# Batching the norm statistics of a Q/K projection by four, and moving the softmax bias ahead of the V pass

**Trace summary.** How to read it: one execution, slowest core, us unless ns; L and a number is a source line. 1 busy time by engine, 2 the same in 40 slices (tenths; PEclk the granted TensorE clock), 3 DMA queues, 4 the chain that set the end, 5 groups by cost and what they waited for, 6 DMA issues and landing times.

```text
span 4234.7 us, 40409 instructions; the slowest of 8 cores (4209.9 to 4234.7 us)
## 1 busy us (share of the span) xinstructions
PE 2876.8 (68%) x12324; PEld 864.1 (20%) x12324; DVE 1531.8 (36%) x2032; ACT 2382.1 (56%) x2515; POOL 107.7 (3%) x201
## 2 busy tenths in 40 slices
PE   0355555978777777777777777777777773357575
PEld 0111112322122112212212212212212220123232
DVE  3444445322223232323332323232332234264655
ACT  3300000188787878878878878878878881012121
POOL 1000000000000000000000000000000001000000
PEclk9999997999999999999999999999999996688888
DMA  7411012300001010010010010010001002524241
GB/s 180 128 40 35 25 40 44 77 3 9 19 13 29 15 37 20 24 30 27 16 39 16 27 31 24 21 37 15 29 15 37 15 24 76 91 50 100 50 100 60
DMA packets 173286, 176.75 MB, mean 42 GB/s; under 512 B 112656, under 2 KB 137232, under 8 KB 173088
## 3 DMA queue, kind: packets, MB, share of 16 engines
q1 hardware_dynamic: 145792, 100.71, 10.0%
q0 software_dynamic: 22688, 65.07, 6.0%
q10 hardware_dynamic: 4608, 8.39, 0.5%
HBM read 96.49 MB, written 67.14 MB: 39 GB/s over the span
## 4 chain that ended last, share of the span: by engine, by line
PE 39%; ACT 28%; DVE 14%; issue 9%; SPq 4%; DMA 3%; DVEq 2%; ACTq 1%; POOL 0%; POOLq 0%
ACT exp_sb L831 27%; PE ps_o L821 15%; PE ps_sc L757 9%; PE ps_sc L334 6%; SPq L997 4%; PE ps_sc L454 3%; PE ps_bcj L874 2%; PE ps_w L610 2%; DVEq L44 2%; DVE sqb_sb L298 1%; DVE stage L863 1%; PE ps_w L304 1%; DVE qstage L346 1%; DVE kT_sb L361 1%; DVE xrT_sb L1027 1%
## 5 line engine op out<-in xcount | busy, mean ns | idle before, releaser
L831 ACT ACTIVATE exp_sb<-ps_sc,bias_cols 128x1024 bf16<-128x1024 f32 x2048 | 2181.4, 1111 | 484.2 <-PE ps_sc L757 480.4
L821 PE MATMUL ps_o<-exp_sb,v_sb 128*65 128x512 bf16 x3968 | 1198.7, 383 | 494.6 <-ACT exp_sb L831 415.6
L757 PE MATMUL ps_sc<-qtc_sb,kT_sb 64*128 64x512 bf16 x4096 | 809.3, 393 | 0.6 <-DVE bias_cols L510 0.6
L858 DVE COPY stage<-ps_o 65x512 f32<-65x512 f32 x128 | 82.2, 681 | 1586.1 <-PE ps_o L844 1586.1
L821 PEld LDWEIGHTS ps_o<-exp_sb,v_sb 128*65 128x65 bf16 x3968 | 282.9, 109 | 1046.5 <-issue 1040.3
L863 DVE RECIPROCAL stage<-stage 1x512 f32<-1x512 f32 x128 | 419.5, 3315 | 6.5 <-issue 0.9
L492 ACT ACTIVATE nmag_sb<-prod_sb 1x8 f32<-1x8 f32 x1 | 0.2, 208 | 670.5 <-DVE prod_sb L488 670.5
L757 PEld LDWEIGHTS ps_sc<-qtc_sb,kT_sb 64*128 64x128 bf16 x4096 | 196.0, 93 | 863.0 <-issue 863.0
L1116 PE MATMUL ps_wo<-wvt_sb,kact_sb 128*128 128x512 bf16 x512 | 131.1, 418 | 141.2 <-DVE gg_sb L1134 128.9
L1056 PE MATMUL ps_wo<-wrt_sb,xrT_sb 128*128 128x512 bf16 x512 | 124.8, 404 | 126.4 <-DVE xkT_sb L1036 86.8
L304 PE MATMUL ps_w<-sqb_sb,ones128b 128*1 128x512 bf16 x128 | 48.4, 378 | 214.6 <-DVE sqb_sb L298 214.6
(11 more groups left out here) (107 smaller groups left out, 1534.6 us busy)
## 6 DMA issues: line engine op xcount, KB each, us to landing
x_sb<-x SPq DMA_DIRECT2D x64, 512.0 KB, 5.0
x_h<-x1r_sb POOLq DMA_DIRECT2D x32, 512.0 KB, 3.0
x1c_sb<-x_h POOLq DMA_DIRECT2D x8, 2048.0 KB, 18.4
out<-ob_sb SPq DMA_DIRECT2D x8, 2048.0 KB, 10.3
xa_h<-xa_sb ACTq DMA_DIRECT2D x32, 256.0 KB, 4.6
qt_h<-qstage POOLq DMA_DIRECT2D x64, 128.0 KB, 2.2
qtc_sb<-qt_h SPq DMA_DIRECT2D x16, 512.0 KB, 4.1
attn_h<-attnb SPq DMA_DIRECT2D x128, 64.0 KB, 2.2
```

The costliest lines, as they stand in the source:

```text
L757: e.matmul(ps_sc[:, (bp + r2) * 512:(bp + r2 + 1) * 512], kT_sb[lo:lo + 64, pj * S + kt * 128: pj * S + (kt + 1) * 128], qtc_sb[lo:lo + 64 ...
L821: e.matmul(ps_o[r2][0:65, :], v_sb[:, (kt - 1) * HW + hh * 65: (kt - 1) * HW + hh * 65 + 65], exp_sb[:, (bpo + r2) * 512:(bpo + r2 + 1) * ...
L831: e.activation(exp_sb[:, bp * 512:(bp + 2) * 512], ps_sc[:, bp * 512:(bp + 2) * 512], AF.Exp, bias=bias_cols[:, pj:pj + 1], scale=0.125),
```

**Starting point.**

| what | value |
|---|---|
| time, median of 3 runs (lowest to highest) | 4232.31 us (4226.98 to 4307.52) |
| the profiled execution: its time, and its span | 4236.47 us, 4234.7 us |
| busy: TensorE matmul / VectorE / ScalarE | 2876.8 / 1531.8 / 2382.1 us |
| L334, Q/K projection matmuls, x1024 | 124.6 + 122.9 us busy |
| L304, sum of squares, x128 | 48.4 us busy, 378 ns each; idle before it 214.6 us, put down to the squaring of L298 |
| L308, largest sum, x128 | 86.9 us busy, 679 ns each |
| Q/K pass, first to last projection matmul | 153.2 to 653.8 us |
| granted TensorE clock, 200 to 600 us | 1.00 |

**Computes.**

```python
def attn(x, g, b, Wq, Wk, Wv, Wo):          # S=4096, D=1024, 16 heads of 64
    x = layernorm(x) * g + b
    q, k, v = heads(x @ Wq), heads(x @ Wk), heads(x @ Wv)
    w = softmax(q @ k.T / 8)                # any constant may be subtracted per head
    return heads_joined(w @ v) @ Wo
x = x + layernorm(attn(layernorm(x), ...))
x = x + layernorm(ffn(layernorm(x), ...))   # token mix, sigmoid gate, squared relu
```

**Change tried.**

`emit_norm` no longer acts on each tile; it collects four and then does the four squarings (into one buffer of four tiles), the four matmuls (into four PSUM banks) and the four maxima, with one wait between each kind of work. The first squaring waits for the copy by one drain per four tiles, where there had been one per tile. The chain that makes `bias_cols` is moved, with its instructions, from the end of the V pass to the end of the Q/K pass; its 16 reductions and eight broadcasts are kept. The load of the V weights and the filling of `v_sb` with ones stand behind it in program order. The first attention matmul now waits for the copies of the V pass by itself.

```diff
-        def emit_norm(idx_qm, src_ap):
-            ph.op("vector", lambda e, a=src_ap: e.tensor_mul(sqb_sb[:], a, a), inc=s_v)
-            sq_chk = s_v.n
-            ph.wait("tensor", s_v, sq_chk)
-            if norm_red_chk:
-                ph.wait("tensor", s_v, norm_red_chk[-1])
-            ph.op("tensor", lambda e:
-                  e.matmul(ps_w3[0:1, 0:512], ones128b[:], sqb_sb[:], start=True, stop=True),
-                  inc=s_t)
-            ph.wait("vector", s_t)
-            ph.op("vector", lambda e, i=idx_qm:
-                  e.reduce_max(qm_sb[0:1, i:i + 1], ps_w3[0:1, 0:512], axis=AX.X), inc=s_v)
-            norm_red_chk.append(s_v.n)
+        norm_banks = [ps_w3, ps_bcj, ps_o[0], ps_o[1]]
+        norm_st = {"u": 0, "mm_chk": 0, "red_chk": fold1.get("cp_vec", 0), "buf": []}
+
+        def emit_norm(idx_qm, dst_ap):
+            norm_st["buf"].append((idx_qm, dst_ap))
+            norm_st["u"] += 1
+            if norm_st["u"] % 4 == 0:
+                ph.drain("vector")
+                if norm_st["mm_chk"]:
+                    ph.wait("vector", s_t, norm_st["mm_chk"])
+                for j2, (idx, dst) in enumerate(norm_st["buf"]):
+                    ph.op("vector", lambda e, j2=j2, dst=dst:
+                          e.tensor_mul(sq4_sb[:, j2 * 512:(j2 + 1) * 512], dst, dst),
+                          inc=(s_v if j2 == 3 else None))
+                sq_done = s_v.n
+                ph.wait("tensor", s_v, sq_done)
+                if norm_st["red_chk"]:
+                    ph.wait("tensor", s_v, norm_st["red_chk"])
+                for j2 in range(4):
+                    ph.op("tensor", lambda e, j2=j2:
+                          e.matmul(norm_banks[j2][0:1, 0:512], ones128b[:],
+                                   sq4_sb[:, j2 * 512:(j2 + 1) * 512],
+                                   start=True, stop=True),
+                          inc=(s_t if j2 == 3 else None))
+                norm_st["mm_chk"] = s_t.n
+                ph.wait("vector", s_t, norm_st["mm_chk"])
+                for j2, (idx, dst) in enumerate(norm_st["buf"]):
+                    ph.op("vector", lambda e, j2=j2, idx=idx:
+                          e.reduce_max(qm_sb[0:1, idx:idx + 1],
+                                       norm_banks[j2][0:1, 0:512], axis=AX.X),
+                          inc=(s_v if j2 == 3 else None))
+                norm_st["red_chk"] = s_v.n
+                norm_st["buf"] = []
...
                         pj_uses.append(s_pjv.n)
-                        ph.drain("vector")
                         emit_norm(o * QC + ch, qstage_sb[slot][:])
...
         pass1_pjt = s_pjt.n
+
+        ph.drain("vector")
+        for j2 in range(2 * NP):
+            ph.op("vector", lambda e, j2=j2:
+                  e.reduce_max(qkm_sb[0:1, j2:j2 + 1], qm_sb[0:1, j2 * QC:(j2 + 1) * QC],
+                               axis=AX.X),
+                  inc=(s_v if j2 == 2 * NP - 1 else None))
...
+        bias_ready = s_v.n
+
         r_p1.close()
         r_w1.close()
...
         ph.wait("tensor", d_wv, wv_loaded)
+        ph.wait("tensor", s_v, bias_ready)
...
                     if kt == 0:
                         ph.wait("tensor", s_v, bias_ready)
+                        if qc == 0 and pj == 0:
+                            ph.wait("tensor", s_pjv, qkv_evac_done)
```

More of the change, by code:

```diff
@@ L179, in build_nc @@
         xat_sb = Rx(nc.sbuf_tensor("xat_sb", [128, 2 * CT * 512], BF16, side="right"))
-        sqb_sb = Rx(nc.sbuf_tensor("sqb_sb", [128, 512], BF16, side="right"))
+        sq4_sb = Rx(nc.sbuf_tensor("sq4_sb", [128, 4 * 512], BF16, side="right"))
         r_w1 = ExitStack()
@@ L228, in emit_fold1 @@
                     cp_chk = s_v.n
+            fold1["cp_vec"] = cp_chk
             fold1["bias_mm_t"] = s_t.n
@@ L293, in build_nc @@
         xat_w_chk = {}
-        norm_red_chk = []
         qts_chk = {}
-        def emit_norm(idx_qm, src_ap):
-            ph.op("vector", lambda e, a=src_ap: e.tensor_mul(sqb_sb[:], a, a), inc=s_v)
-            sq_chk = s_v.n
-            ph.wait("tensor", s_v, sq_chk)
-            if norm_red_chk:
-                ph.wait("tensor", s_v, norm_red_chk[-1])
-            ph.op("tensor", lambda e:
-                  e.matmul(ps_w3[0:1, 0:512], ones128b[:], sqb_sb[:], start=True, stop=True),
-                  inc=s_t)
-            ph.wait("vector", s_t)
-            ph.op("vector", lambda e, i=idx_qm:
-                  e.reduce_max(qm_sb[0:1, i:i + 1], ps_w3[0:1, 0:512], axis=AX.X), inc=s_v)
-            norm_red_chk.append(s_v.n)
+        norm_banks = [ps_w3, ps_bcj, ps_o[0], ps_o[1]]
@@ L369, in build_nc @@
         pass1_pjt = s_pjt.n
+        ph.drain("vector")
[4 more added lines that the diff above has]
+                  inc=(s_v if j2 == 2 * NP - 1 else None))
+        ph.drain("vector")
+        ph.op("vector", lambda e: e.tensor_tensor(
+            prod_sb[0:1, :], qkm_sb[0:1, 0:NP], qkm_sb[0:1, NP:2 * NP], ALU.mult), inc=s_v)
+        ph.drain("vector")
+        ph.wait("scalar", s_v)
+        ph.op("scalar", lambda e: e.activation(nmag_sb[0:1, :], prod_sb[0:1, :], AF.Ln))
+        ph.drain("scalar")
+        ph.op("scalar", lambda e: e.activation(nmag_sb[0:1, :], nmag_sb[0:1, :], AF.Exp,
+                                               scale=0.5, bias=cln8_sb[:]), inc=s_s)
+        ph.wait("vector", s_s)
+        ph.op("vector", lambda e: e.tensor_scalar_mul(nmag_sb[0:1, :], nmag_sb[0:1, :], -1.0),
+              inc=s_v)
+        nmag_chk = s_v.n
+        bias_copy_chk = 0
+        for j in range(NP):
+            ph.wait("tensor", s_v, nmag_chk)
+            if j > 0:
+                ph.wait("tensor", s_v, bias_copy_chk)
+            ph.op("tensor", lambda e, j=j:
+                  e.matmul(ps_o[0][0:128, 0:1], ones2f[0:1, :], nmag_sb[0:1, j:j + 1],
+                           start=True, stop=True), inc=s_t)
+            ph.wait("vector", s_t)
+            ph.op("vector", lambda e, j=j:
+                  e.tensor_copy(bias_cols[:, j:j + 1], ps_o[0][0:128, 0:1]), inc=s_v)
+            bias_copy_chk = s_v.n
+        bias_ready = s_v.n
         r_p1.close()
@@ L477, in build_nc @@
         qkv_mm_done = s_pjt.n
[L479 to L512, removed]
         r_wv.close()
```

**After the run.** The kernel now needs 3.3% less time.

The changed kernel takes 4096.0 us (median of 10 runs), the kernel before 4235.1 us (median of 10): a ratio of 0.967, 95% interval 0.966 to 0.968. The forecast of 4088 us, with 4066 to 4125, holds the time.

The account below looks back on a forecast made before the run. The prediction took the Q/K pass to be bound by TensorE's round trip through copy, squaring and norm matmul, not by an engine. Making it once per four tiles saves 144 us: 4232 - 144 = 4088 us, range 4066 to 4125.

Parts of the forecast that it names:

- A group of four tiles would cost 11.0 us: Q/K pass: projection 6.9 us, last copy 0.35 and 0.75, drain 0.1, squarings 1.7, hand-over 0.25, norm matmuls about 1.0.
- 4 x 0.43 = 1.7: Q/K pass: the four squarings of a group, 0.43 us each, counted within the group's 11.0 us.
- The cost of four tiles before, 15.5 us: Q/K pass before the change: one tile takes 3.91 us, 128 tiles about 503 us; four tiles taken as 15.5 us.
- The clock would stay at full level: Q/K pass: a clock drop from one unbroken TensorE idle of about 3 us per group was thought unlikely.
- the forecast's way to a slower kernel: Q/K pass: granted clock halves, group about 19 us, 112 us more, time 4344 us; chance of slower 0.02.
- The bias chain, moved from behind the V pass to before it: Ahead of the V pass: chain moves with its whole length, V weight load and fill wait behind it; priced at nothing.
- Maxima, copies and transposed loads would fit under the projections: Four maxima (2.7 us) and next copies fit under the next group's projections; transposed loads keep up with shorter V-pass chunks.
- the 144 us that the forecast saved: Q/K pass: 32 groups at 11.0 us in place of 15.5 save 32 x 4.5 = 144 us.

**Why the prediction was right, and where its terms were off.**

**The main cause.** TensorE waited for a round trip through VectorE (copy, squaring) after every tile of the Q/K pass, because the small norm matmul stood ahead of the next projection in its program order. The change batches four tiles, so TensorE waits 32 times in place of 128: its wait for the squaring fell from 214.6 to 88.2 us, and the pass, from the first to the last projection matmul, from 500.6 to 362.4 us, which is 138.2 of the 139.5 us that the span lost. It is the wait and not the work: with the kernel before left unbatched and only the norm matmul put one tile later, all 128 norms stayed, TensorE's wait for the squaring fell to 1.3 us, and the pass to 275.1 us (4009.3 us in all).

**A group of four tiles would cost 11.0 us: right at full clock.** A group measured 10.81 us. The four squarings took 1.43 us in all, not 4 x 0.43 = 1.7, since their records overlap; that is the mis-sized term. The cost of four tiles before, 15.5 us, was sized a little low: the mean tile took (655.85 - 158.31) / 127 = 3.92 us from norm matmul to norm matmul, which makes 15.7.

**The clock would stay at full level, since TensorE had been idle for almost half of the pass before: wrong, by about 18 us.** The granted clock in the changed pass was 0.95, and 11 of 31 groups ran in part at 1.2 GHz (in one, 16 matmuls took 5.31 us). These took 12.4 to 12.6 us, the others 10.80 on average, and all together 11.39: 31 x 0.59 = 18 us. The argument looked at the share of idle time, and that share doesn't order the kernels. One tile per round trip had waits of 1.7 us and a clock of 1.00 with TensorE 57% busy; two tiles had waits of 2.04 us and 0.90 with 71% busy; four had 2.77 us and 0.95 with 75% busy; four with the idle filled by 12 more matmuls had 0.3 us of waiting for squarings in all, 1.00, and a pass of 340.5 us. What decides which group is slow stays open: the waits ahead of the slow groups (2.6 to 3.1 us) and of the others (2.7 to 2.9 us) are about the same. The trace of the kernel before had a sign of this already. On its slowest core, and on four others at the same tile, one wait grew to 1.98 us, and the eight matmuls behind it took 3.19 us in place of 1.90 on the slowest core, with weight loads 0.43 us apart, the lower level (on the three other cores, after the same wait, they stayed at full clock):

```profile
635.33 0.38 PE L304 MATMUL ps_w<-sqb_sb,ones128b 128*1 128x512 bf16 x1 [1.98 <-DVE sqb_sb L298]
...
635.64 3.19 PE L334 MATMUL ps_sc<-xat_sb,wk_sb 128*128 128x512 bf16 x8
...
636.49 0.15 PEld L334 LDWEIGHTS ps_sc<-xat_sb,wk_sb 128*128 128x128 bf16 x1 [0.28 <-issue]
636.92 0.15 PEld L334 LDWEIGHTS ps_sc<-xat_sb,wk_sb 128*128 128x128 bf16 x1 [0.28 <-issue]
```

The Trainium skill says in "TensorE: Matmul & The Clock Gate", section "A second HAM failure mode: psum-queue depth-cycling", that short idles between groups of matmuls can make the clock swing between its two levels while the median matmul still reads 379 ns. The trace agrees: the median projection matmul of the changed kernel reads 379 ns, as before the change, with the clock at 0.95. So the forecast's way to a slower kernel was a real mechanism with a price more than ten times too high: it had every matmul of every group at the lower clock, 19 us per group in place of 11, which is 32 x 8 = 256 us against the 18 measured.

**The bias chain, moved from behind the V pass to before it, was priced at nothing: right.** The gap ahead of the V pass grew by 12.8 us, and the stretch from the V pass to attention shrank by 10.6. With the chain put back and the batching kept, the kernel took 4088.2 us, no longer than the changed one's 4096.0.

**Maxima, copies and transposed loads would fit under the projections: right.** The projection of a group runs unbroken, and TensorE waits for the loads once, at the start (84.6 us, 82.7 before).

**Why 4088 came so near 4096.** In part by luck: errors nearly cancel. To the 144 us that the forecast saved, the cheaper group adds some 32 x 0.2 = 6 us, and the dearer tile of before some 128 x 0.045 = 6 us (3.92 us against the 3.875 of the forecast). The clock took about 18 us back, which leaves the 138 measured in the pass. Of the 8 us between forecast and measured time, some 5 are the saving (139.5 us of span against 144), and 3 are the time before, 4235.1 us in ten executions against the 4232.3 that the forecast started from.

**What to carry to other kernels.**

When a matmul that reads VectorE's product stands in TensorE's program order ahead of work that doesn't depend on it, price the wait by the timeline, from one such matmul to the next, and not by busy shares: here no engine was more than 57% busy in the pass before. Batching by four made the waits a quarter in number but longer each (2.77 us for 1.7), so the time waited fell from 214.6 to 88.2 us only; putting the dependent matmul one tile later removed it, which was worth 87 us more in the pass than the batch of four (275.1 against 362.4 us). When waits are merged, look at the granted clock of the stretch as well, since fewer but longer waits can cost clock that many short ones did not.

**What the runs showed of the hardware that was not expected.**

More matmuls made the pass shorter: 384 more than in the changed kernel, put where TensorE had stood still, took 21.9 us from it, some 18 through the clock and some 4 because the norm matmuls followed the squarings sooner (after 0.15 us in place of 0.25). And the clock fell with shorter idles than the 2.77 us of the changed kernel: with groups of two, after waits of 2.04 us, the pass was granted 0.90, less than with groups of four, while 1.7 us waits, four times as many as with groups of four, left it at 1.00 from 200 to 600 us on the slowest core.
